# Where Pool waits around the column of zeros between two gathers of a graph network

### Which function is being tuned?

```python
# layer 0
agg_h = segment_sum(feat_n[src], dst)
agg_e = segment_sum(edge_feat, dst)
rst = concatenate([agg_h, agg_e], axis=1) @ weight
# layer 1
messages = edge_val[:, None] * embeddings[edge_src]
neighbor_emb = segment_sum(messages, edge_dst)
```

### Which lines change?

The write of zeros stays. The gather no longer waits for the column in front of it; the column waits, before it is written, for the column written one tile earlier (the first waits for none). The sum over all columns is counted by the same semaphore.

```diff
         for n, k in enumerate(self.tiles(g)):
             t = self.place(g) + k
+            written = self.place(g) - HEAD + n
+            if written:
+                pool.wait_ge(self.paused, written)
             pool.memset(self.rest[:, :], 0.0).then_inc(self.paused, 1)
-            pool.wait_ge(self.paused, self.place(g) - HEAD + n + 1)
             pool.indirect_dma_start(out=to[:, k * w:k * w + D], out_offset=None, in_=self.table,
                                     in_offset=bass.IndirectOffsetOnAxis(ap=self.edges.src[:, t:t + 1], axis=0))\
                 .then_inc(self.gathered[g % self.ring], 16)
```

### Where does the old version spend its time?

How to read it: one execution, slowest core, us unless ns; L and a number is a source line. 1 busy time by engine, 2 the same in 40 slices (tenths; PEclk the granted TensorE clock), 3 DMA queues, 4 the chain that set the end, 5 groups by cost and what they waited for, 6 DMA issues and landing times. The chain is left out here.

```text
span 2175.8 us, 35585 instructions
## 1 busy us (share of the span) xinstructions
PE 1802.7 (83%) x10583; PEld 1413.6 (65%) x10584; DVE 1249.2 (57%) x3264; ACT 708.5 (33%) x1624; POOL 984.2 (45%) x1571
## 2 busy tenths in 40 slices
PE   7499689876485999999975999869999764999976
PEld 5266466554354999999962556546776642888865
DVE  6654796985565454444458657734454575333336
ACT  4222334443530121212127941123322231233324
POOL 0576786785111222222220547878877000455542
PEclk9999899988696999999986899979999886999998
DMA  7565554554641101011114324444444227122234
GB/s 237 153 155 139 151 143 122 148 139 109 252 182 46 37 29 37 30 36 33 33 48 138 97 61 158 114 124 112 137 123 122 86 90 320 56 65 63 65 80 133
DMA packets 171241, 239.50 MB, mean 110 GB/s; under 512 B 74145, under 2 KB 139261, under 8 KB 168692
## 3 DMA queue, kind: packets, MB, share of 16 engines
q0 software_dynamic: 42336, 112.74, 18.4%
q1 hardware_dynamic: 116884, 113.45, 16.1%
q10 hardware_dynamic: 11904, 11.96, 1.7%
HBM read 184.86 MB, written 56.12 MB: 111 GB/s over the span
## 5 line engine op out<-in xcount | busy, mean ns | idle before, releaser
L656 POOL DMA_INDIRECT agg_message<-table,edges_src x638 | 624.4, 979 | 177.7 <-POOL agg_rest L654 172.2
L2825 PEld LDWEIGHTS ex_p_h<-ex_xT,ex_own_up 128*128 128x128 f32 (+1 forms) x2464 | 281.3, 192 | 2.7 <-issue 1.4
L2825 PE MATMUL ex_p_h<-ex_xT,ex_own_up 128*128 128x128 f32 (+1 forms) x2464 | 282.0, 276 | 1.0 <-DVE ex_xT L2876 1.0
L2784 POOL DMA_INDIRECT ex_x<-moe_in,route_token_at x58 | 57.3, 987 | 311.8 <-PE ex_p_x L2815 242.3
L2880 DVE COPY ex_own_up<-moe_up 128x1280 f32 x114 | 100.5, 882 | 168.7 <-PE ex_p_h L2825 167.9
L654 POOL MEMSET agg_rest<- 128x1 f32 x638 | 75.6, 119 | 185.0 <-DMA table<-layer_XN 74.9
L715 PE MATMUL agg_partial<-agg_message,moe_up 128*64 128x321 f32 x638 | 113.7, 495 | 44.2 <-issue 22.0
L2950 POOL DMA_INDIRECT ex_x<-moe_in,route_token_at x66 | 64.3, 975 | 174.1 <-PE ex_p_x L2981 93.8
L2868 ACT ACTIVATE ex_gate_h<-ex_p_h 128x640 f32<-128x640 f32 x56 | 39.4, 704 | 315.3 <-PE ex_p_h L2825 315.3
L3021 ACT COPY ex_own_up<-moe_up 128x1024 f32 x66 | 68.9, 1046 | 209.9 <-PE ex_p_h L2994 169.4
L2994 PEld LDWEIGHTS ex_p_h<-ex_xT,ex_own_up 128*128 128x128 f32 x1024 | 119.3, 195 | 16.2 <-issue 14.9
(11 more groups left out here) (666 smaller groups left out, 3708.3 us busy)
## 6 DMA issues: line engine op xcount, KB each, us to landing
moe_up<-in_f_w SPq DMA_DIRECT2D x8, 1386.0 KB, 20.1
agg_message<-in_edge_rows SPq DMA_DIRECT2D x54, 192.0 KB, 3.9
agg_message<-table,edges_src POOLq DMA_INDIRECT x638
sums<-agg_span SPq DMA_DIRECT2D x107, 80.2 KB
moe_up<-in_f_w SPq DMA_DIRECT2D x4, 2048.0 KB, 14.7
moe_down<-in_f_w SPq DMA_DIRECT2D x4, 2048.0 KB, 31.5
sums<-agg_span SPq DMA_DIRECT2D x107, 64.0 KB
moe0b_down<-in_f_w SPq DMA_DIRECT2D x8, 768.0 KB, 9.3
```

The source lines that it names most:

```text
L656: pool.indirect_dma_start(out=to[:, k * w:k * w + D], out_offset=None, in_=self.table, in_offset=bass.IndirectOffsetOnAxis(ap=self.edges.s ...
L2825: return pe.matmul(to, own_up[:, o:o + n], xT[:, k * D + c * P:k * D + (c + 1) * P], start=(c == 0), stop=(c == 1))
```

### How fast was the old version?

| | |
|---|---|
| time, median of 3 runs | 2177.92 us (2177.54 to 2179.3) |
| profiled execution, own time | 2177.88 us |
| its span | 2175.8 us |
| PE busy | 1802.7 us (83%) |
| DVE busy | 1249.2 us (57%) |
| Pool busy | 984.2 us (45%) |
| ACT busy | 708.5 us (33%) |
| DMA queue of the gathers (q0) | 42336 packets, 112.74 MB |

### What was predicted before the run?

Pool's pace was taken to set the end in the mixer's later part, PE being nearly full for long stretches elsewhere. About 25 us of a 40 us ceiling gave 2177.9 - 25 = 2153 us, 2130 to 2184 us in 8 of 10 cases.

### Faster or slower?

The edit saved 1.2% of the run time.

The kernel after took 2152.83 us (median, 2150.83 to 2155.71) against 2178.6 us for the kernel before (the three runs shown above and one more): a ratio of 0.9883, 95% interval 0.9870 to 0.9896, so 25.8 us or 1.2% faster. The profiled spans are 2175.8 us before and 2148.8 us after.

A forecast was written before the change was run, and what follows sets the result against it.

The forecast's parts named there:

- Nearly all of the 0.27 us ahead of each gather goes, 172 us of Pool's time, and a group takes 6.5 us: On Pool, between zeros and gather: dropping the gather's wait removes nearly all 0.27 us, 172 us total; six-tile groups take about 6.5 us.
- 25 us come back, of some 40 us of idle time of PE: PE's idle time: 22.0 us, 4.0 us and another 10 to 15 us give a ceiling of about 40 us; about 25 us return.
- Pool's pace sets the later part of the mixer: Later mixer: Pool's pace sets the end; PE begins products at 483.16 and 491.15 us, exactly one group of Pool apart.
- Pool will then meet its ring of four slots: After the gain, Pool meets its ring of four slots; one reason for expecting about 25 us of about 40 us.
- The gathers' landing releases PE at 483 and 491 us, where the page names nobody: Later mixer: PE's idle 2.18 and 2.98 us before its products, shown without releaser, was taken for the gather's landing.
- Waits of 4.0 us for gathers in layer 1's keys and attention: Layer 1's keys and attention: such PE idle time sums to 4.0 us, counted towards the ceiling of about 40 us.
- The new wait of a column for the column one tile earlier is free: On Pool: the new wait is for a column written a whole gather earlier, so it should cost nothing.
- The strongest way to slower, that DVE works slower beside a gather, 0.48 us in place of 0.28 us: Rival: Pool's pause served DVE, whose operation took 0.28 us there, 0.48 us beside a gather; about 2199 us; slower given 0.20.
- The 43 us: Rival's addition to DVE: two operations per group in 107 groups, each stretched by 0.2 us; half taken as on the path.

### Why was the prediction right?

The main cause of the measured 25.8 us: Pool's indirect gathers went from one in 1.33 us to one in 1.25 us, and PE waits for them in the later part of layer 0's mixer. The mixer became 295.8 - 278.9 = 16.9 us shorter, 16.3 us of it in that later part, where the last 139 gathers of the layer took 14.0 us less from first to last. Of these 14.0 us, 138 x 0.08 = 11 us are the period itself; the other 3 us are mostly fewer long steps from gather to gather, 2 of over 1.6 us in place of 9. When the pace was put back by a wider column of zeros (1.34 us from gather to gather) without putting back the wait, the mixer took 294.8 us and the kernel 2176.02 us against 2180.25 us before.

The time was forecast as 2153 us and measured as 2152.83 us. The mechanism was right: the end of the mixer goes at Pool's pace. That the forecast came within 0.2 us was luck, since Pool's gain per tile was mis-sized and the parts of the sum came out otherwise than forecast. The 25 us was estimated from idle time of PE and not from Pool's 172 us, so the largest error did not enter it.

- "Nearly all of the 0.27 us ahead of each gather goes, 172 us of Pool's time, and a group takes 6.5 us": wrong by more than a factor of three. This is the step that failed. 0.08 us went, a group takes 6 x 1.25 = 7.5 us, and Pool was given 638 x 0.08 = 51 us. The row of the profile names the column as releaser of the whole idle time, and I read all of it as the price of the wait. With neither column nor wait in the kernel, 0.30 us still lay ahead of each gather.
- "25 us come back, of some 40 us of idle time of PE": right in total, in part on another footing. The waits in front of the products in the mixer fell by 18.7 us, and 7.9 us came back as a wait for the mixer's own chain on DVE, as forecast. The sum had no term for PE's own speed: the mixer's 1356 matmuls took 6.3 us less as the mean granted clock of the stage rose from 0.90 to 0.92. 10.6 us of idle time and 6.3 us of PE's busy time make the 16.9 us. Whether the faster matmuls would have shortened the stage by themselves, no run separates.
- "Pool's pace sets the later part of the mixer": right. At the same matmul of PE, 0.6 us had been won in the first 176 us of the mixer and 16.3 us were won behind it. In the first part Pool's gathers came to start 7.2 us earlier than before the change, but the wait for a free slot of the ring grew from 8.9 to 13.6 us and left 2.7 us of it.
- "Pool will then meet its ring of four slots": not where it mattered. The waits for a slot grew in the first part only; in the later part there is none in either kernel.
- "The gathers' landing releases PE at 483 and 491 us, where the page names nobody": borne out. Both waits ended 2.9 us after the group's last gather had ended on Pool. With the pace slowed again such waits grew to 28.6 us, with the change they are 10.5 us.
- "Waits of 4.0 us for gathers in layer 1's keys and attention": not what came back. After the change the waits for messages there are 3.7 + 1.2 = 4.9 us. Layer 1 still gave 7 to 9 us, since with the change in layer 0 alone the kernel kept 16.9 us of the gain. Attention became 3.1 us shorter, 1.7 us of it busy time of PE at a clock of 0.98 in place of 0.96, and the feed-forward 2.7 us, almost all of it idle time. 0.08 us on each of layer 1's 319 gathers is about 25 us of Pool's time; the feed-forward could take little of it, as its PE is busy for 242.3 of 244.1 us.
- "The new wait of a column for the column one tile earlier is free": right. With a column of its own for each tile, and so without any such wait, the ratio to before is 0.9892 (0.9875 to 0.9908) against 0.9883 (0.9870 to 0.9896) with it.
- "The strongest way to slower, that DVE works slower beside a gather, 0.48 us in place of 0.28 us": the reading was wrong. The mixer has 35 writes of the shift matrix. Before the change 20 of them took 0.48 us, and all 20 were ones during which a gather ended; the one that lay wholly inside a gather took 0.28 us. After the change 15 lie wholly inside, all at 0.28 us, and only 2 of the 35 took 0.48 us. I had set one long and one short operation side by side and given the difference to the gather as such. The 43 us also counted two such writes per group; the trace has one, 106 in all.

### What carries over to other kernels?

Idle time that the profile puts down to a wait is an upper bound of what the wait costs: take the period of the whole loop, and ask how much of the gap the engine would leave without it. For an engine that paces a stage, the gain is about the change of its period times the count of its turns behind its last wait for the others (here 11 us by that product, 16.3 us measured for that part of the mixer); a lead that it wins ahead of such a wait is mostly lost in it. The idle time that the paced engine shows is the check. A dummy operation that restores the old pace without the old wait is a cheap way to tell pace from order.

### What did the runs show of the hardware?

Two indirect gathers of 128 rows of 1 KB on Pool, with nothing between them, start 1.25 us apart: 0.95 us busy and 0.30 us idle. A write of one column of zeros in between changes neither the time from start to start nor that of the gather, as it runs 0.11 to 0.12 us and leaves 0.19 us. Waiting for that write's semaphore makes the period 1.33 us. The Trainium skill, GPSIMD Engine Reference, section "Elementwise — side-by-side cycle accounting", gives about 156 ns for the dispatch of one instruction in DVE's column; for Pool its row names two software steps and no time. So it has no price for the 0.30 us of this trace, and what fills them no run here shows.

In the mixer, a write of 128x128 by DVE into which a gather's end falls took 0.48 us in 20 of 20 cases before the change, and in 2 of 10 after it (the other 8 took 0.28 to 0.29 us), while one wholly inside a gather took 0.28 us (1 case before, 15 after). All 22 long writes ended 0.05 us after the gather did. A gather's end is not enough by itself: before the mixer, 6 of 7 such writes of the kernel before took 0.28 to 0.29 us. The Trainium skill, DMA: Bandwidth & Descriptors, section "SWDGE vs HWDGE vs iDMA", says that Pool writes its descriptors into SBUF, which DVE can lock it out of in one of its modes. The traces do not tell which of the two engines held up the other here.
